# Reciprocals of the time mix's denominators: a guess exp(-ln d) on ScalarE and a Newton step on VectorE

**Trace summary.** One profiled execution on the slowest core, in us unless ns is written; L12 is line 12 of the kernel. 1 busy time (PEld: TensorE's weight loads), 2 busy tenths in 40 slices (PEclk: granted clock), 3 DMA queues, 4 the chain that ended last, 5 costly groups with the idle time before them and its releaser, 6 DMA issues.

```text
span 461.2 us, 5465 instructions; the slowest of 8 cores (442.4 to 461.2 us)
## 1 busy us (share of the span) xinstructions
PE 400.7 (87%) x1910; PEld 313.4 (68%) x1910; DVE 342.6 (74%) x590; ACT 257.5 (56%) x491; POOL 134.7 (29%) x154
## 2 busy tenths in 40 slices
PE   0489896999969886699999999999996889999996
PEld 0468675889959665488888888857775768754542
DVE  4699897998999995995465465376769885658673
ACT  1959967788615347547334264225149786537551
POOL 3061034130114465800000000056338582442110
PEclk9979998999989899788888888888899789999999
DMA  8873080606005904251654976333652233400001
GB/s 181 248 210 70 1 244 2 182 2 182 2 0 140 272 2 114 91 123 61 182 183 128 279 213 213 130 87 76 193 189 91 92 99 124 144 0 0 24 25 46
DMA packets 26731, 53.52 MB, mean 116 GB/s; under 512 B 1232, under 2 KB 1616, under 8 KB 26704
## 3 DMA queue, kind: packets, MB, share of 16 engines
q1 hardware_dynamic: 26704, 53.18, 39.7%
HBM read 52.12 MB, written 1.05 MB: 115 GB/s over the span
## 4 chain that ended last, share of the span: by engine, by line
PE 40%; DVE 28%; ACT 13%; issue 9%; POOL 5%; DMA 3%; SPq 0%; POOLq 0%; DVEq 0%; ACTq 0%
PE ps L1848 10%; PE ps L1778 7%; PE ps L1958 3%; PE ps L1782 3%; PE ps L1823 3%; DVE tm_x_lo L1125 2%; ACT tm_mx L775 2%; PE ps L1649 2%; PE ps L1650 2%; DVE tm_ab L1210 2%; PE ps L1654 2%; ACT tm_hT L768 2%; ACT xa_E L978 2%; PE ps L1946 2%; DMA raw<-in_w_gate 2%
## 5 line engine op out<-in xcount | busy, mean ns | idle before, releaser
L1649 PE MATMUL ps<-tm_x_hi,w_hi 128*128 128x512 f32 (+2 forms) x192 | 65.3, 356 | 10.5 <-ACT tm_x_hi L795 6.1
L1650 PE MATMUL ps<-tm_x_hi,w_lo 128*128 128x512 f32 (+2 forms) x192 | 64.5, 352 | 0.0
L1108 DVE TENSOR_TENSOR w_lo<-raw,w_hi 128x2048 fp32r<-128x2048 f32 x17 | 39.1, 2299 | 20.4 <-ACT w_hi L739 20.4
L1649 PEld LDWEIGHTS ps<-tm_x_hi,w_hi 128*128 128x128 f32 x192 | 37.6, 196 | 18.3 <-issue 5.7
L1654 PE MATMUL ps<-tm_x_lo,w_hi 128*128 128x512 f32 (+2 forms) x192 | 44.8, 354 | 4.1 <-DVE tm_x_lo L1125 4.1
L739 ACT ACTIVATE w_hi<-raw 128x2048 fp32r<-128x2048 f32 x17 | 32.5, 1916 | 23.7 <-DMA raw<-in_w_value 14.0
L1650 PEld LDWEIGHTS ps<-tm_x_hi,w_lo 128*128 128x128 f32 x192 | 37.8, 197 | 4.1
L1654 PEld LDWEIGHTS ps<-tm_x_lo,w_hi 128*128 128x128 f32 x192 | 33.4, 199 | 10.2 <-DVE tm_x_lo L1125 4.8
L663 POOL TENSOR_TENSOR ln_sc<-ln_mv,eps 128x1 f32<-128x1 f32 (+1 forms) x6 | 2.1, 350 | 115.6 <-DVE ln_mv L1410 115.6
L1778 PE MATMUL ps<-cm_x_hi,w_hi 128*128 128x512 f32 x64 | 28.8, 449 | 5.6 <-DVE cm_rl L1356 4.1
L820 ACT ACTIVATE raw<-raw 128x2048 f32<-128x2048 f32 x12 | 23.0, 1916 | 13.1 <-DMA raw<-in_w_down 12.9
(11 more groups left out here) (251 smaller groups left out, 1071.9 us busy)
## 6 DMA issues: line engine op xcount, KB each, us to landing
raw<-in_w_gate SPq DMA_DIRECT2D x8, 1024.0 KB, 7.8
raw<-in_w_up SPq DMA_DIRECT2D x8, 1024.0 KB, 6.2
raw<-in_w_down SPq DMA_DIRECT2D x8, 1024.0 KB, 6.1
raw<-in_w_key SPq DMA_DIRECT2D x5, 1024.0 KB, 8.5
raw<-in_w_value SPq DMA_DIRECT2D x5, 1024.0 KB, 7.4
tm_xi<-in_x SPq DMA_DIRECT2D x2, 1024.0 KB, 13.2
raw<-in_w_recept SPq DMA_DIRECT2D x2, 1024.0 KB, 7.5
raw<-in_w_q SPq DMA_DIRECT2D x2, 1024.0 KB, 6.4
```

Of the source, the lines that this page charges most:

```text
L1108: v.tensor_tensor(w_lo[n % RING][:, :, :], raw[i % RAW][:, :, :], w_hi[n % RING][:, :, :].bitcast(F32), ALU.subtract).then_inc(lo_done, 1)
L1649: mm(out[:, 0:N[c]], w_hi[i][:, k, cols], xh[k], start=k == 0, stop=False)
L1650: mm(out[:, 0:N[c]], w_lo[i][:, k, cols], xh[k], start=False, stop=False)
```

**Timings so far.**

- median of two runs: 464.24 us
- profiled execution: 463.0 us
- its span on the slowest core: 461.2 us (cores from 442.4 to 461.2)
- granted TensorE clock, slowest core: 0.903
- busy: PE / PEld / DVE / ACT / POOL: 400.7 / 313.4 / 342.6 / 257.5 / 134.7 us

**Task.**

```python
def wkv_scan(k, v, w, u):
    ew = exp(clip(w, -20, 20))
    def step(carry, kv):
        a, b = carry
        kt, vt = kv
        ekt = exp(clip(u + kt, -20, 20))
        out = (a + ekt * vt) / (b + ekt + 1e-08)
        ek = exp(clip(kt, -20, 20))
        return (ew * a + ek * vt, ew * b + ek), out
...
r = sigmoid(xr @ W_recept)
wkv = wkv_scan(k, v, w, u)
x = x + r * wkv @ W_out
```

**Change tried.** ScalarE computes a first guess of each pair's reciprocal as exp(-ln d): an Ln with scale 1e-19, and an Exp with scale -1 and bias ln 1e-19. The guess is written over the pair's receptance exponentials `er`. VectorE makes one Newton step, dn = guess * (2 - dn * guess), in two passes over the pair, in place of two reciprocals. GpSimd bounds `er` to at most 1e26 ahead of the denominator, and VectorE's pass that reads `er` waits for that. Since `er` now holds the guess, ScalarE's receptances of the last chunk wait until the pair's reciprocals of the chunk before are done.

```diff
+MOST = 1e26
+LOG_SCALE = 1e-19
...
 # GpSimd
+            def tm_bounded(c, h):
+                n = 2 * (c - PRE) + h + 1
+                pool.wait_ge(er_done, 2 * n)
+                e = er[h][:, :, 0:N[c]]
+                g.tensor_scalar(e, e, MOST, 0.0, ALU.min, ALU.max).then_inc(er_bounded, 1)
...
                 pair = 2 * (c - PRE) + h
                 pool.wait_ge(num_done, pair + 1)
+                pool.wait_ge(recip_y, pair + 1)
                 for m in range(2):
-                    pool.wait_ge(recip_y, 2 * pair + m + 1)
...
                 if own:
+                    tm_bounded(c, 0)
                     tm_numerators(c, 0)
                 if c > PRE:
                     tm_gated(c - 1, 1)
+                if own:
+                    tm_bounded(c, 1)
+                if c > PRE:
                     tm_y_low(c - 1, 1)
                 if own:
                     tm_numerators(c, 1)
...
 # ScalarE
                     act.wait_ge(r_done, KT * (c - PRE) + m + 1)
+                    if m % 2 == 0 and c > PRE:
+                        act.wait_ge(recip_y, m // 2 + 1)
...
+            def tm_guess(c, h):
+                pair = 2 * (c - PRE) + h
+                act.wait_ge(wkv, wkv_before(c, h) + WKV_OWN - 1)
+                guess = er[h][:, :, 0:N[c]]
+                s.activation(guess, den[h][:, :, 0:N[c]], ACT.Ln, scale=LOG_SCALE).then_inc(log_done, 1)
+                act.wait_ge(log_done, pair + 1)
+                s.activation(guess, guess, ACT.Exp, bias=log_bias[:, :], scale=-1.0).then_inc(guess_done, 1)
...
             tm_highs(c + 1, 0)
             tm_receptance(c, 2)
             tm_receptance(c, 3)
+            tm_guess(c, 0)

             c = PRE + 1
...
             tm_receptance(c, 0)
             tm_receptance(c, 1)
+            tm_guess(c - 1, 1)
             magnitudes(next(mags))
             tm_y_high(c - 1, 0)
             tm_exponentials(c, 2)
...
             tm_receptance(c, 3)
             magnitudes(next(mags))
             tm_y_high(c - 1, 1)
+            tm_guess(c, 0)
             magnitudes(next(mags))
+            tm_guess(c, 1)
             tm_y_high(c, 0)
             tm_y_high(c, 1)
...
 # VectorE, recurrence
-                dve.wait_ge(er_done, g - KT * PRE)
+                dve.wait_ge(er_bounded, pairs + 1)
...
 # VectorE, reciprocals
-                dve.wait_ge(wkv, wkv_before(c, h) + WKV_OWN - 1)
-                for m in range(2):
-                    dn = den[h][:, m, 0:N[c]]
-                    v.reciprocal(dn, dn).then_inc(recip_y, 1)
+                pair = 2 * (c - PRE) + h
+                dn, guess = den[h][:, :, 0:N[c]], er[h][:, :, 0:N[c]]
+                dve.wait_ge(guess_done, pair + 1)
+                v.tensor_tensor(dn, dn, guess, ALU.mult).then_inc(newton, 1)
+                dve.wait_ge(newton, pair + 1)
+                v.scalar_tensor_tensor(out=dn, in0=dn, scalar=2.0, in1=guess, op0=ALU.subtract, op1=ALU.mult,
+                                       reverse0=True).then_inc(recip_y, 1)
```

More of the change, by code:

```diff
@@ L11 @@
+import math
 import numpy as np
@@ L135, in build_program @@
     eps = small("eps", [P, 2, 5])
+    log_bias = small("log_bias", [P, 1])
     zero = small("zero", [P, 5])
@@ L350, in build_program @@
     wkv, y_done, yhi_done, ylo_done = sem("wkv"), sem("y_done"), sem("yhi_done"), sem("ylo_done")
-    num_done, recip_y = sem("num_done"), sem("recip_y")
+    num_done, guess_done, recip_y = sem("num_done"), sem("guess_done"), sem("recip_y")
+    log_done, newton, er_bounded = sem("log_done"), sem("newton"), sem("er_bounded")
     out_done, res_done = sem("out_done"), sem("res_done")
@@ L541, in _ @@
             g.memset(magic[:, :], MAGIC)
+            g.memset(log_bias[:, :], math.log(LOG_SCALE))
             g.memset(zero[:, :], 0.0).then_inc(consts_done, 1)
```

**Estimate beforehand.** It took a chain mostly on VectorE to set the time mix's end: ScalarE's last guess at 166.5 us, Newton ending at 168 instead of 165.4, then the order as before, so about 3 us more: 467 us, range 460 to 471.

**After the run.** The kernel now needs 1.2% less time.

The changed kernel takes 460.25 us (median of 11 executions, 456.01 to 481.67), the kernel before 463.25 us (median of 10): the ratio is 0.9882, 95% interval 0.9843 to 0.9922. The ratio is not that of the two medians (0.9935): it sets the six executions of the changed kernel in which no core had a low TensorE clock (458.0 us on the mean) against those of the kernel before, which all had such cores, by the clocks of the profiled execution and by the times of the others.

What follows compares the result with a forecast made beforehand.

Steps and rivals of the forecast that it cites:

- the two passes of a Newton step: VectorE, time mix: two passes, 1.4 us, replace a reciprocal pair of 3.3 to 3.4; 8 us less over four pairs.
- a table load of its own: ScalarE, each guess: Ln and Exp 0.6 us each, plus 1.28 us load for each if not loaded together; 3.8 us, else 1.3.
- the second pair's guess: ScalarE, ahead of Abs and high part: high part slips from 142.64 to about 146.5, VectorE's receptance pass to 150.4, 4 us late.
- VectorE's last step: End of the time mix on VectorE: last Newton step ends at 168 us instead of 165.4.
- The sum for the last guess: ScalarE, receptances, Abs, high part, guess, Abs, guess in a row: 154 + 2 + 0.7 + 3.8 + 2 + 3.8 = 166.5 us.
- About 3 us more: Whole kernel: about 3 us longer with table loads, as Newton ends at 168 us instead of 165.4.
- the tail: Everything after the last Newton step at 168 us: order as before, so the kernel takes about 3 us more.
- The rival: ScalarE without table loads: last guess ends at 160, Newton at 161, kernel takes 460 us; chance one in four.

**Why the prediction was right about the chain and wrong about the direction.**

The main cause of the measured gain is TensorE's clock, not the reciprocals. In the profiled execution of the kernel before, cores 2, 3, 6 and 7 ran from about 181 to 340 us at a granted clock of 0.81 (apart from some 3 us at half clock), between the two levels of 1.2 and 2.4 GHz, and took 456 to 461 us where the others took 442 to 448. In that of the changed kernel no core did. After the last reciprocal the slowest core of before had 295.8 us to go (165.4 to 461.2), the slowest of the changed kernel 284.6 (169.2 to 453.8): 3.8 us were lost in the time mix and 11.2 gained behind it, on work that nobody had touched. Core 0, near full clock in both, gained nothing: 445.4 us before, 449.6 after. In what follows a low core is one whose mean granted clock in an execution is under 0.93, and a span on like clocks is the median span of the cores that are not low. That the clock is enough was shown by putting one wait on TensorE, ahead of the output projection, into the kernel before, with its reciprocals kept: 454.8 us against 463.1 on the same chip, with low cores in 1 of 10 executions instead of 24 of 25. That the change itself costs time was shown on a chip where the kernel before had low cores in only 3 of 13 executions: there the changed kernel was slower, 456.8 against 454.6 us by the medians, and by a ratio of 1.007 (1.0035 to 1.0105) against the executions of before without a low core.

Point by point:

- That the two passes of a Newton step cost 1.4 us in place of 3.4 was right: 0.68 and 0.69 us in the trace for three of the four pairs, 0.69 and 1.11 for the last. VectorE's busy time fell by 6.9 us, 8 were forecast.
- That each Ln and each Exp would bring a table load of its own was right: eight loads of 1283 ns, one ahead of each of the four Ln and each of the four Exp behind them. A guess, one Ln and one Exp with their loads, took 4.0 us (142.7 to 146.7), 3.8 were forecast. The Trainium skill (ScalarE: Activation LUTs, "Table sets: the hidden batching unit") lists a set that has both functions, so that one load would serve; in this trace it did not come out so: the loads alternate, and the set loaded for each Ln did not serve the Exp behind it.
- That the second pair's guess would hold up Abs, the high part, the low part and so GpSimd's bound on the receptances was right: VectorE's pass over them was put at 150.4 us and started at 151.06, after 6.62 us of waiting for the bound. That the size is so near is in part luck: the high part began at 148.5 us, not at the forecast 146.5, as the receptances ahead of the guess were already 1.9 us later than before, and the low part (1.46 us, 2.30 forecast) and the bound (0.61, about 1 forecast) were shorter. With the bound moved ahead of the low part that wait was gone, and on like clocks the spans were 445.6 us, level with before on that chip (446.2), where the changed kernel was 3 to 4 us above before on two other chips. So this one place in GpSimd's order costs some 4 us. It is not all that eats VectorE's saving: with it gone VectorE still waited 3.5 us for GpSimd's numerators and 3.4 us for two guesses.
- That VectorE's last step would end at 168 us was right to 1.2 us (169.2). The sum for the last guess, though, comes to 166.3 and not 166.5, and has no term for the two receptances it names first (0.66 us); the guess ended at 167.3. "About 3 us more" is what the kernel costs on like clocks: 451.0 against 447.1 us on one chip, 450.8 against 447.8 on another. The fourth output tile is later still (175.1 against 169.4 us), because TensorE starts the output projection late.
- The step that failed is the tail, "From there the order is as before, so I expect about 3 us more", which made a slower kernel of it. The order was as before; the speed was not: 11.2 us came back there, for the 3.8 lost ahead of it. The forecast took the tail's length over from a core that ran it at 0.81, and did not ask whether it would do so again. The view by cores showed it: 0.90 on four cores beside 0.96 on the rest, 16 us apart.
- The rival, 460 us without table loads, has the measured time by accident: the loads were there. That the median also lies just inside the range (460 to 471) is the clock's doing too.

The Trainium skill (TensorE: Matmul & The Clock Gate, "Seeing it yourself") describes a limiter that takes a whole die to 13/16 of the clock, a third state. The 0.81 of these rows agrees. The extent does not: cores 0 and 1 ran the same stretch at 0.98 (200 to 300 us) while cores 2 and 3 of their die were at 0.81, and in other executions it was 0 and 1, 4 and 5, or 6 and 7.

What in the changed kernel keeps the clock is open. Its pauses do not: with both filled by extra matmuls it had low cores in 2 of 7 executions, against 6 of 10 unfilled and 16 of 18 before on that chip. (On a fourth chip, where the kernel before had low cores in all 7 executions, the filled one had them in all 4; the unfilled one was not run there.) A later entry into the channel mix is not enough: alone, in the kernel before, it left low cores in 6 of 6 executions and took 466.9 us. What the kernels with few low cores share is an output projection that starts at 154 to 156 us instead of 149. That this is the cause is not shown: in the kernel before, the later start was tried only together with the pause.

**What to carry to other kernels.**

Look at the granted clock of each core before forecasting: where the end is set by cores at 0.81, a shift of TensorE's work can change how often they fall there, and that was worth up to 16 us between the cores of one execution here, more than the change; quote a gain on like clocks, and on more than one chip. Work moved to an idle engine lands in that engine's order: a step that another engine already waits for (the bound) belongs ahead of work that is needed later (the low part). A function of another table set costs its load each time it alternates, here 2.6 of a guess's 4 us.

**What the runs showed of the hardware.**

- The reduced clock comes by pairs of cores: in all executions listed but one, low cores are 0 and 1, 2 and 3, 4 and 5, or 6 and 7 together (in the one, core 6 was at 0.939 and core 7 at 0.922). In the executions of 471 us and more some cores were at 0.81 to 0.87 on the mean, not only near 0.90.
- How often it comes depends on the chip: the kernel before had low cores in 24 of 25, 3 of 13, 16 of 18 and 7 of 7 executions on four chips, with medians from 454.6 to 472.8 us.
- With one wait of 4.85 us on TensorE, from 149 us on, 2 of 80 cores were low, and 98 of 200 without it on that chip; the low clock had begun at about 181 us. With one of 5.51 us that ended at 175 us, 20 of 48 cores were low, and 56 of 144 without it.
